# Issuing the two loads of VO from ScalarE's queue instead of SyncE's in a fused attention and expert kernel

## The chip, the cores and the metric

The kernel runs on one core of a Trainium2 chip. The metric is the device time in microseconds of one launch. Before the change it is 564.97 us, the median of three runs (564.06 to 565.33).

## What is computed

The input `x` is (4, 512, 128). It is normalised along its last axis, and three things are added up: `x` itself, a multi-head attention and a top-1 mixture of experts, both taken of the normalised tokens.

```python
xn = _layernorm(x, axis=-1)
# attention: 16 heads, rank 64, dim 128
xq = einsum('btd,hrd->bthr', xn, Q)
xk = einsum('bud,hrd->buhr', xn, K)
attn = softmax(einsum('bthr,buhr->bthu', xq, xk) / sqrt(dim), axis=3)
a = einsum('bthu,bud,hde->bte', attn, xn, VO)
# experts: 8 of them, 2048 tokens, capacity int(1.25 * 2048 / 8) = 320
combine, dispatch = top1_gate(tokens, wg, capacity)
h = relu(einsum('ecm,emf->ecf', dispatched, w1) + b1)
f = combined(einsum('ecf,efm->ecm', h, w2) + b2)
return x + a + f
```

`VO` is (16, 128, 128) in fp32, one 128x128 matrix for each head: 16 x 128 x 128 x 4 bytes, 1.05 MB.

## The kernel before, in words

Batches times heads make 64 steps, in 16 quads of four heads (`Step`, `steps`). Each engine runs the same list of parts, `one(quad, k)`, written as a software pipeline: in the turn of head `n`, TensorE makes the scores of head `n`, the row maxima of head `n + 1`, the products with the tokens of head `n - 1`, the output products with `VOp` of head `n - 2` (L1071) and the query and key projection of head `n + 4` (L1102 to L1104). Between the parts of the first quad stand one-time parts: the scales of the layer norm, the transposes of the other batches, the router's logits (L1124, L1125), the places of the tokens. The experts are worked through after three quads, and the other quads follow.

Products of fp32 accuracy are made from high and low parts. A projection is evicted by ScalarE as its high part (L704), and VectorE makes the low part (L867, semaphore `lo_ok`). SyncE then copies these halves from SBUF to SBUF into the four layout tiles of a head, `q_hh`, `k_hl`, `q_ml` and `k_1h` (L335 to L345): per pair of heads some twelve copies of 128 KB. SyncE also loads `w_cur`, the projection weights of a later head (`load_w`, L326), from the second turn on. All these DMAs are issued by SyncE, one after another and in the order in which its program lists them; nothing but that order says which goes first. TensorE waits for each tile by its own semaphore (`q_hh_in`, `w_in` and so on).

At the start SyncE issues the loads of `x` (four, `acc`), `Q` and `K` (`qk_raw`) and `wg`. VectorE takes the statistics of a batch when it has landed (L764), in the order of its program: those of batch 1 stand ahead of its first work on the weights (`w_low`, L790). ScalarE takes the square root of the first batch's variance (`root`, L625), which is its first computation, and its next is `w_high(0)` (L630), for which TensorE must have transposed the first weights. `before.py` lets SyncE then run turns -4 and -3 (twelve layout copies of heads 0 and 1), then the two loads of `VO` (L426, L427), then turns -2 to 0: in turn -2 the copies of `q_hh` and `q_ml` for head 2 and `load_w` of head 4, in turn -1 (behind `lo_ok` of head 3) ten more copies and loads.

The first load of `VO`, to `VOp`, brings each head's matrix to 16 x 128 columns of a tile whose rows are 129 wide. The second, to `vo0`, a part of `hidden_buf`, brings row 0 of every head to all 128 partitions, also 1 MB in SBUF. GpSimd waits for both (`vo_in` of 32), subtracts one from the other (L536), and sets the last column; TensorE waits for that (`vo_ok`) only ahead of its first output product (L1071), in turn 2. GpSimd's own DMAs, `load_tokens` (`xa_cur`, L524), go out through a queue of their own, q0 in the profile; SyncE's are in q1.

Of the kernel before, what the change touches and what calls it, by code (L numbers as in the profile page):

```python
# [33 lines left out]
def attention_and_experts(nc, x, Q, K, VO, wg, w1, b1, w2, b2, out):  # L34
    B, T, D = x.shape
    H, R, _ = Q.shape
# [27 lines left out]
    with ctx:  # L64
        def sb(name, shape, dt=fp32):
            return ctx.enter_context(nc.sbuf_tensor(name, shape, dt))
# [4 lines left out]
        def sem(name):  # L71
            return ctx.enter_context(nc.semaphore(name))
# [15 lines left out]
        VOp = sb("VOp", [D, H, D + 1])  # L88
# [37 lines left out]
        vo0 = hidden_buf[:, 0:H * D].rearrange("p (h d) -> p h d", h=H)  # L126
# [39 lines left out]
        vo_in = sem("vo_in")  # L166
# [145 lines left out]
        def _(sp):  # L312
# [7 lines left out]
            def load_w(s):  # L320
                if not s.at_least(8):
                    sp.wait_ge(w_ok, 2)
                if s.at_least(6):
                    sp.wait_ge(proj_made, s.n - 1)
                w = W[:, :, :, :, :].rearrange("d g i s e -> d (g i) (s e)")
                sp.dma_start(w_cur[s.par][:, :, :].rearrange("d s e -> d (s e)").bitcast(fp32),  # L326
                             w[:, bass.ds(s.h, 1), :].rearrange("d o f -> d (o f)").bitcast(fp32))\
                  .then_inc(w_in[s.par], 16)
# [4 lines left out]
            def lay_out_queries(s, half, made):  # L333
                for to in halves:
                    sp.dma_start(q_hh[s.slot][to, :].bitcast(fp32), hi_part(made)[halves[half], :].bitcast(fp32)).then_inc(q_hh_in[s.slot], 16)  # L335

            def lay_out_low_queries(s, half, made):
                sp.dma_start(q_ml[s.slot][R:P, :].bitcast(fp32), lo_part(made)[halves[half], :].bitcast(fp32)).then_inc(q_ml_in[s.slot], 16)

            def lay_out_keys(s, half, made):  # L340
                for to, part in zip(halves, (hi_part(made), lo_part(made))):
                    sp.dma_start(k_hl[s.slot][to, :].bitcast(fp32), part[halves[half], :].bitcast(fp32)).then_inc(k_hl_in[s.slot], 16)

            def lay_out_keys_again(s, half, made):
                sp.dma_start(k_1h[s.slot][R:P, :].bitcast(fp32), hi_part(made)[halves[half], :].bitcast(fp32)).then_inc(k_1h_in[s.slot], 16)  # L345

            def one(quad, k):
                s, a3, a4, a6 = Step(quad, k), Step(quad, k + 3), Step(quad, k + 4), Step(quad, k + 6)
                if a4.real():

                    if k == -4:

                        q, keys = Step(0, 0), Step(0, 1)
                        sp.wait_ge(hi_ok, 1)
                        lay_out_queries(q, 0, q)
                        sp.wait_ge(lo_ok, 2)
                        lay_out_keys(q, 0, keys)
                        lay_out_low_queries(q, 0, q)
                        lay_out_keys_again(q, 0, keys)
                        lay_out_queries(keys, 1, q)  # L360
                        lay_out_keys(keys, 1, keys)
                        lay_out_low_queries(keys, 1, q)
                        lay_out_keys_again(keys, 1, keys)
                    elif k == -3:
                        pass
                    elif k % 2 == 0:
                        sp.wait_ge(lo_ok, a4.n + 1)
                        lay_out_queries(a4, 0, a4)
                        lay_out_low_queries(a4, 0, a4)
                    elif s.real():  # L370
                        sp.wait_ge(scores_made, s.n * 2 + 2)
                        lay_out_queries(a4, 1, a3)
                        lay_out_low_queries(a4, 1, a3)
                        sp.wait_ge(lo_ok, a4.n + 1)
                        lay_out_keys(a3, 0, a4)
                        lay_out_keys(a4, 1, a4)
                        lay_out_keys_again(a3, 0, a4)
                        lay_out_keys_again(a4, 1, a4)
                    else:
                        sp.wait_ge(lo_ok, a4.n + 1)  # L380
                        lay_out_keys(a3, 0, a4)
                        lay_out_keys_again(a3, 0, a4)
                        lay_out_queries(a4, 1, a3)
                        lay_out_low_queries(a4, 1, a3)
                        lay_out_keys(a4, 1, a4)
                        lay_out_keys_again(a4, 1, a4)
                if a6.real() and a6.at_least(4):
                    load_w(a6)
# [32 lines left out]
                        load_w2(e + 1, 1 - q)  # L421


            for k in range(-4, -2):
                one(0, k)
            sp.dma_start(VOp[:, :, 0:D], VO.rearrange("h d e -> d h e")).then_inc(vo_in, 16)  # L426
            sp.dma_start(vo0[:, :, :], VO[:, 0:1, :].rearrange("h o e -> o h e").to_broadcast([D, H, D])).then_inc(vo_in, 16)  # L427
            for k in range(-2, 1):
                one(0, k)

            sp.wait_ge(const_step, 1)
# [190 lines left out]
        def _(act):  # L622
            def root(part, t0, t1):
                act.wait_ge(var_ok, part + 1)
                act.activation(ln[:, 1, t0:t1], ln[:, 0, t0:t1], ACT.Sqrt).then_inc(std_ok, 1)  # L625


            def w_high(j):
                act.wait_ge(w_made, j + 1)
                act.activation(W[:, j // 2 * 4:j // 2 * 4 + 4, j % 2, 0, :], WT[j][:, :].rearrange("d (g e) -> d g e", g=4),  # L630
                               ACT.Copy).then_inc(w_hi_ok, 1)
# [9 lines left out]
                act.activation(w1_hi[q], w1_cur[:, :], ACT.Copy).then_inc(w1_hi_ok, 1)  # L641

            root(0, 0, NT)
            w_high(0)
            w_high(1)
            high_tokens(0)
# [572 lines left out]
```

## Time and profile before

| what | value |
|---|---|
| time, median of 3 runs | 564.97 us |
| span of the profiled execution | 563.8 us |
| TensorE busy | 533.5 us, 95% |
| VectorE busy | 473.5 us, 84% |
| ScalarE busy | 411.0 us, 73% |
| GpSimd busy | 95.5 us, 17% |
| DMA, queue q1, share of 16 engines | 54.3% |

The profile is of one execution. It gives the span, from the first to the last recorded instruction, and no time of its own for the launch around it; the median of the runs is 1.2 us above the span. Busy shares are means over the whole span. Times in the rows below are microseconds from the start of the span. The granted clock of TensorE (PEclk) is given as a part of 2.4 GHz: 1.00 is 2.4 GHz, 0.50 is 1.2 GHz.

### The profile page before, as it was taken

The page shows a single profiled execution, that of the slowest core. Times are in us where ns is not written, and L with a number is a line of the kernel's source. Part 1 is how long each engine was busy: PE and PEld are TensorE (multiplying, and loading weights), DVE is VectorE, ACT ScalarE, POOL GpSimd, SP SyncE. Part 2 cuts the span into 40 slices and gives each one's busy share as a digit, 9 for nine tenths or more (in the row PEclk, how much of TensorE's full clock was granted, in tenths as well). Part 3 has the DMA queues.
Part 4 walks back from the last instruction along what each step waited for, and adds up shares of the span by engine and source line. Part 5 has one row for each costly group of instructions (what it writes and reads, how often), then busy time and mean ns, then how long its engine had stood idle before and what let it go on. Part 6 is the DMA issues. An engine that isn't in the chain of part 4 may idle for free.

```text
span 563.8 us, 10988 instructions
## 1 busy us (share of the span) xinstructions
PE 533.5 (95%) x2761; PEld 442.2 (78%) x2761; DVE 473.5 (84%) x830; ACT 411.0 (73%) x745; POOL 95.5 (17%) x114
## 2 busy tenths in 40 slices
PE   3649999999999999999999999999999999999996
PEld 3438788887998888888888888888888888888884
DVE  6745899997655999999999999999999999999983
ACT  2734788884213888888888888888888888888885
POOL 6330787001211845000000020000000110000000
PEclk9676999999999999999999999999999999999999
DMA  5796866563555566555555565555555655555600
GB/s 149 188 234 165 186 170 164 123 149 92 151 140 147 161 162 155 126 123 121 122 122 128 130 167 130 130 125 123 121 124 121 164 124 122 124 130 130 147 22 19
DMA packets 63861, 76.59 MB, mean 136 GB/s; under 512 B 8896, under 2 KB 36576, under 8 KB 63840
## 3 DMA queue, kind: packets, MB, share of 16 engines
q1 hardware_dynamic: 62176, 72.14, 54.3%
q0 software_dynamic: 1664, 4.20, 2.3%
q8 instruction: 9, 0.15, 0.1%
q14 instruction: 12, 0.10, 0.1%
HBM read 11.29 MB, written 4.72 MB: 28 GB/s over the span
## 4 chain that ended last, share of the span: by engine, by line
PE 91%; DVE 3%; DMA 3%; SPq 1%; issue 1%; ACT 1%; ACTq 0%
PE M L1014 10%; PE OUT L1042 10%; PE SC L1027 10%; PE OUT L1041 10%; PE SC L1028 10%; PE OUT L1043 10%; PE OUT L1071 10%; PE OUT L1102 3%; PE OUT L1103 3%; PE OUT L1104 3%; PE OUT L1168 2%; PE M L1168 2%; DMA w_cur<-W 2%; PE M L1087 1%; DMA qk_raw<-in_L_attn_K 1%; PE SC L1157 1%
## 5 line engine op out<-in xcount | busy, mean ns | idle before, releaser
L823 DVE TENSOR_REDUCE negmax<-M 128x1 fp32r<-128x512 f32 x256 | 170.2, 685 | 33.7 <-PE M L1014 30.1
L668 ACT ACTIVATE probs<-SC 128x1024 f32<-128x1024 f32 x128 | 133.2, 1041 | 73.2 <-PE SC L1028 73.2
L832 DVE TENSOR_TENSOR p_lo<-probs,p_hi 128x1024 fp32r<-128x1024 f32 x128 | 155.3, 1213 | 2.0 <-ACT p_hi L677 1.9
L677 ACT ACTIVATE p_hi<-SC 128x1024 fp32r<-128x1024 f32 x128 | 133.9, 1046 | 0.0
L1014 PE MATMUL M<-k_hl,q_hh 128*128 128x512 f32 x256 | 98.9, 428 | 5.1 <-DMA k_hl<-lo_made 3.8
L1027 PE MATMUL SC<-q_hh,k_hl 128*128 128x512 f32 x256 | 101.5, 397 | 0.2 <-issue 0.2
L1028 PE MATMUL SC<-q_ml,k_1h 128*128 128x512 f32 x256 | 101.0, 395 | 0.0
L1042 PE MATMUL OUT<-p_hi,xa_cur 128*128 128x512 f32 x252 | 99.9, 396 | 0.0
L1041 PE MATMUL OUT<-p_hi,xa_cur 128*128 128x512 f32 x252 | 99.5, 395 | 0.0
L1043 PE MATMUL OUT<-p_lo,xa_cur 128*128 128x512 f32 x252 | 99.3, 394 | 0.0
L661 ACT ACTIVATE y_sb<-OUT,rden 128x128 f32<-128x128 f32 x256 | 80.3, 374 | 2.7 <-DVE rden L839 2.6
L1071 PEld LDWEIGHTS OUT<-VOp,o_sb 128*128 128x128 f32 x512 | 66.9, 191 | 6.3 <-ACT o_sb L684 1.1
L1071 PE MATMUL OUT<-VOp,o_sb 128*128 (+1 forms) x512 | 67.5, 275 | 0.7 <-ACT o_sb L684 0.7
L1014 PEld LDWEIGHTS M<-k_hl,q_hh 128*128 128x128 f32 x256 | 49.0, 193 | 16.0 <-issue 4.4
L1028 PEld LDWEIGHTS SC<-q_ml,k_1h 128*128 128x128 f32 x256 | 48.7, 190 | 11.2
L1041 PEld LDWEIGHTS OUT<-p_hi,xa_cur 128*128 128x128 f32 x252 | 47.3, 188 | 11.6 <-issue 0.3
L1027 PEld LDWEIGHTS SC<-q_hh,k_hl 128*128 128x128 f32 x256 | 49.1, 192 | 9.1 <-issue 0.6
L1043 PEld LDWEIGHTS OUT<-p_lo,xa_cur 128*128 128x128 f32 x252 | 47.3, 188 | 11.2
L1042 PEld LDWEIGHTS OUT<-p_hi,xa_cur 128*128 128x128 f32 x252 | 47.3, 188 | 10.6
L684 ACT ACTIVATE o_sb<-OUT 128x512 f32<-128x512 f32 x63 | 37.7, 598 | 24.4 <-PE OUT L1043 24.2
L867 DVE TENSOR_TENSOR lo_made<-OUT,hi_made 128x512 fp32r<-128x512 f32 x60 | 41.5, 691 | 8.9 <-ACT hi_made L704 7.0
L861 DVE TENSOR_TENSOR acc<-acc,y_sb 128x512 f32 (+1 forms) x64 | 42.9, 671 | 1.5 <-ACT y_sb L661 1.5
(168 smaller groups left out, 564.6 us busy)
## 6 DMA issues: line engine op xcount, KB each, us to landing
q_hh<-hi_made SPq DMA_DIRECT2D x124, 128.0 KB, 2.3
k_hl<-hi_made SPq DMA_DIRECT2D x62, 128.0 KB, 2.3
k_hl<-lo_made SPq DMA_DIRECT2D x62, 128.0 KB, 2.4
q_ml<-lo_made SPq DMA_DIRECT2D x62, 128.0 KB, 2.4
k_1h<-hi_made SPq DMA_DIRECT2D x62, 128.0 KB, 2.4
w_cur<-W SPq DMA_DIRECT2D x60, 128.0 KB, 2.0
w_cur<-in_L_ffn_w SPq DMA_DIRECT2D x16, 256.0 KB, 3.0
xa_cur<-xa POOLq DMA_DIRECT2D x8, 256.0 KB, 2.6
```

The costliest lines, as they stand in the source:

```text
L661: last = act.activation(y_sb[:, n, :], OUT[half][:, c:c + D], ACT.Copy, scale=rden[:, n:n + 1])
L668: act.activation(probs[half][:, :], SC[half][:, :], ACT.Exp, scale=SCALE)
L677: act.activation(p_hi[s.par][:, half * 2:half * 2 + 2, :].rearrange("p n t -> p (n t)"), SC[half][:, :], ACT.Exp, scale=SCALE).then_inc(p_ ...
L823: dve.tensor_reduce(negmax[s1.par][:, j % 2, j // 2 * 32:j // 2 * 32 + 1], M[j % 2][:, :], AX.X, ALU.max, negate=True).then_inc(max_ok, 1)
L832: dve.tensor_tensor(lo, probs[half][:, :], hi.bitcast(fp32), ALU.subtract).then_inc(p_lo_ok, 1)
L1014: pe.matmul(M[j % 2][:, :], q_hh[s1.slot][:, j * P:(j + 1) * P], k_hl[s1.slot][:, :], start=True, stop=True).then_inc(m_made, 1)
L1027: pe.matmul(o, k_hl[s.slot][:, key], q_hh[s.slot][:, :], start=True, stop=False)
L1028: last = pe.matmul(o, k_1h[s.slot][:, key], q_ml[s.slot][:, :], start=False, stop=True)
L1041: pe.matmul(o, xa_cur[:, 0, u, :], p_hi[before.par][:, u, :], start=u == 0, stop=False)
L1042: pe.matmul(o, xa_cur[:, 1, u, :], p_hi[before.par][:, u, :], start=False, stop=False)
L1043: last = pe.matmul(o, xa_cur[:, 0, u, :], p_lo[before.par][:, u, :], start=False, stop=u == NT - 1)
L1071: last = pe.matmul(OUT[n // 2][:, c:c + D + 1], o_sb[s2.par][:, n * P:(n + 1) * P], VOp[:, bass.ds(s2.h, 1), :].rearrange("d o e -> d (o e ...
```

## The change

The two `dma_start` of `VO` leave SyncE's program, where they stood between turns -3 and -2, and go into ScalarE's, behind `root(0, 0, NT)` and ahead of `w_high(0)`. Sources, destinations, sizes and the semaphore are the same, and no wait is added.

```diff
@@ sync
-            for k in range(-4, -2):
-                one(0, k)
-            sp.dma_start(VOp[:, :, 0:D], VO.rearrange("h d e -> d h e")).then_inc(vo_in, 16)
-            sp.dma_start(vo0[:, :, :], VO[:, 0:1, :].rearrange("h o e -> o h e").to_broadcast([D, H, D])).then_inc(vo_in, 16)
-            for k in range(-2, 1):
+            for k in range(-4, 1):
                 one(0, k)
@@ scalar
             root(0, 0, NT)
+            act.dma_start(VOp[:, :, 0:D], VO.rearrange("h d e -> d h e")).then_inc(vo_in, 16)
+            act.dma_start(vo0[:, :, :], VO[:, 0:1, :].rearrange("h o e -> o h e").to_broadcast([D, H, D])).then_inc(vo_in, 16)
             w_high(0)
```

## Rows read from the trace of the kernel before

**Rows 1.** The page, part 1: busy us, share of the span, instructions of each engine

```profile
PE 533.5 (95%) x2761; PEld 442.2 (78%) x2761; DVE 473.5 (84%) x830; ACT 411.0 (73%) x745; POOL 95.5 (17%) x114
```

**Rows 2.** Chain that ended last, 0 to 62 us: start us, us, what

```profile
30.48 8.83 DMA w_cur<-W
...
50.82 0.80 PE M L1014
...
52.99 0.25 PE M L1014
...
56.70 0.70 DVE lo_made L867
...
58.81 0.23 PE SC L1027
...
59.71 0.89 PE OUT L1071 x8
```

**Rows 3.** Timeline, PE, 32 to 48 us: start, us, line, xcount [idle before <-releaser]

```profile
32.04 0.31 PE L1087 MATMUL M<-ident_r,negmax 128*33 128x128 f32 x2 [0.78 <-DVE negmax L823]
...
39.45 0.77 PE L1102 MATMUL OUT<-xp,w_cur 128*128 128x512 f32 x1 [7.10 <-DMA w_cur<-W]
...
40.87 0.21 PE L1124 MATMUL OUT<-wg_r,xp 128*128 128x16 f32 x1
...
47.34 0.35 PE L1125 MATMUL OUT<-wg_r,xp 128*128 128x8 f32 x1
```

**Rows 4.** Timeline of SyncE's queue, 22 to 32 us

```profile
22.68 0.84 SPq L426 DMA_DIRECT2D VOp<-in_L_attn_VO  x1
23.57 1.61 SPq L427 DMA_DIRECT2D hidden_buf<-in_L_attn_VO  x1
25.22 4.58 SPq L335 DMA_DIRECT2D q_hh<-p_hi  x2
...
30.48 0.64 SPq L326 DMA_DIRECT2D w_cur<-W  x1
```

**Rows 5.** DMA issues of the whole run: KB each, median us from issue to landing

```profile
k_hl<-hi_made SPq DMA_DIRECT2D x62, 128.0 KB, 2.3
...
w_cur<-W SPq DMA_DIRECT2D x60, 128.0 KB, 2.0
...
hidden_buf<-in_L_attn_VO SPq DMA_DIRECT2D x1, 1024.0 KB, 13.1
```

**Rows 6.** DMA packets by queue, MB, share: from 26, 28, then 31, one us each

```profile
q1 hardware_dynamic: 153, 0.31, 102.1%
...
q1 hardware_dynamic: 357, 0.19, 71.4%
...
q1 hardware_dynamic: 295, 0.15, 50.2%
q0 software_dynamic: 50, 0.15, 36.9%
```

**Rows 7.** Windows: stretch, us, PE, PEld, DVE, ACT, POOL busy, PEclk, DMA share, GB/s

```profile
8.00:9.00 1.00, 0.43 (x2) 0.47 (x3) 0.88 (x4) 0.00 (x0) 0.47 (x1) 1.00 1.19 283
...
17.00:18.00 1.00, 0.00 (x0) 0.00 (x0) 0.97 (x7) 0.00 (x0) 0.00 (x0) 1.00 0.95 205
...
39.40:47.70 8.30, 8.25 (x36) 7.99 (x37) 0.69 (x1) 1.97 (x2) 1.71 (x3) 0.50 0.71 167
```

**Rows 8.** Timeline of ACT, DVE and PE before the first head, 6 to 21 us

```profile
6.42 0.20 ACT L625 ACTIVATE ln<-ln 128x4 f32<-128x4 f32 x1 [4.39 <-DVE ln L774]
...
9.36 0.87 DVE L764 BATCH_NORM_STATS2 stats<-acc 128x6 f32<-128x128 f32 x4 [0.48 <-DMA acc<-in_L_attn_x]
9.69 0.60 ACT L630 ACTIVATE W<-OUT 128x512 fp32r<-128x512 f32 x1 [3.06 <-PE OUT L969]
...
19.00 1.19 PE L1014 MATMUL M<-k_hl,q_hh 128*128 128x512 f32 x2 [3.80 <-DMA k_hl<-lo_made]
...
20.30 1.28 DVE L823 TENSOR_REDUCE negmax<-M 128x1 fp32r<-128x512 f32 x2
```

## The prediction

> **What bounds the kernel now.** I read the page first, then the chain that ended last, then the timeline of the stretch where the chain leaves TensorE. TensorE is busy for 533.5 us of the span of 563.8 [rows 1], so a change at the start can only win idle time of TensorE, or slow time of its clock, and whatever it wins there stays won to the end, because behind the first two heads TensorE hardly waits. The chain shows where such time lies: one piece of 8.83 us is a DMA, a load of `w_cur` issued at 30.48 [rows 2]. TensorE ends its last work before it at 32.04 + 0.31 = 32.35, then stands still for 7.10 us until 39.45, and the projection of head 4 (L1102) is released by that load [rows 3]. The load moves 128 KB and takes 2.0 us in the median of the run, here over four times that [rows 5]. So the stretch is bound by a late transfer, and the question is what made it late.
>
> SyncE's queue answers that. The two loads of VO are issued at 22.68 and 23.57, 0.84 and 1.61 us; the two copies of `q_hh` behind them need 4.58 us from 25.22 on; only then, at 30.48, comes `w_cur` [rows 4]. The second load of VO takes 13.1 us to land, until 23.57 + 13.1 = 36.7 [rows 5]. The packets say why. From 26 to 27 us the queue is full of the first load, 0.31 MB in 1 us; from 28 to 29 the second runs alone at 0.19 MB, 357 packets at a share of 71.4% [rows 6]. At these paces the loads hold the queue for 1.05 / 0.31 = 3.4 and 1.05 / 0.19 = 5.5 us, longer where others share, and everything issued behind them waits.
>
> **The change part by part.** *What leaves SyncE.* At 22.68 SyncE goes straight to turn -2: three copies and `w_cur`, four issues. Behind nothing but copies they go out at the copies' pace: 128 KB at 205 GB/s [rows 7] is 0.64 us each, so `w_cur` is issued by about 25.3 and lands 2.0 us later at about 27.3. Even with 2 us of backlog that is 29.3, three us ahead of 32.35. The ten copies of turn -1 wait for `lo_ok` of head 3 and are then needed only for head 2, behind the logits. What is late next at 32.35 is therefore nothing that I can see: the wait of 7.10 us goes whole.
>
> *What the clock gives back.* From 39.40 to 47.70 TensorE runs at a granted 0.50, which is 1.2 GHz [rows 7], after it had stood still from 32.35. Without that stand it should arrive with 2.4 GHz. Three terms follow. The projection at 1.2 GHz takes 40.87 - 39.45 = 1.42 us [rows 3]; matmuls of 512 columns at 2.4 GHz follow each other at 0.23 [rows 2], three are 0.69, a gain of 0.73. The 32 matmuls of the logits start from 40.87 to 47.34 [rows 3]: 6.47 / 31 = 0.209 us each. No row has them at 2.4 GHz. The nearest is L1071, with a full weight load and 129 columns, 0.89 / 8 = 0.111 [rows 2]; the gain is 31 x 0.098 = 3.0. Its bounds are 0, if the pace were not the clock's, and 3.2, if it halves; I take 3.0, because row L1071 also loads a full set of weights for each matmul. Behind that, up to the low part of head 5 at 56.70 + 0.70, the chain has TensorE from 50.82 to 52.99 + 0.25 = 53.24 [rows 2], 2.4 us; half of it, 1.2, is the upper bound and 0 the lower (VectorE's own row maxima could fill it). I take 0.7, as VectorE's maxima lie between those matmuls.
>
> *What comes to ScalarE.* Two issues behind L625. It starts at 6.42; the issues take 0.84 + 1.61 by SyncE's rows, to 8.87, and ScalarE's next work starts at 9.69 after 3.06 us of idling for TensorE [rows 4, 8]. That leaves 0.8 us for setting up the addresses: cost 0. If the queue is full, an issue is held; the first of SyncE's copies behind both loads lost 4.58 - 2 x 0.6 = 3.4 us that way. That is the upper bound, and no third DMA stands behind them on ScalarE, so I stay at 0.
>
> *What the moved data meet.* The first data come about 2 us after the issue, at about 8.4. Two things are then under way or soon to come. SyncE's first loads still move 0.28 MB from 8 to 9 [rows 7]. In the row for 31 to 32 two queues of different engines share evenly, 0.15 MB each [rows 6]; so up to 0.9 us is lost on the rest of `x`. Batch 1 is what counts, because VectorE's statistics wait for it at 9.36 and its work on the weights stands behind them [rows 8]. K is nearly home by then. Between 0 and 0.6 us; I take 0.2.
>
> The Trainium skill (DMA: Bandwidth & Descriptors, Queues, rings and completion order) says that each DMA engine takes turns between the queues that have work for it; by that rule the loads of VO take half from whatever SyncE has under way. The trace agrees, in the evenly shared microsecond above.
>
> Then the first layout copies, from 14.5 on, the last needed of which lands at 19.00 [rows 8]. The first load of VO is through at 8.4 + 3.4 + 0.9 = 12.7. The second, at its pace alone of 0.19, would be at 12.7 + 5.5 = 18.2, so some 0.5 MB of it still flows when the copies begin to move at about 15.6. At an even share the copies have 0.1 MB per us until about 18.8, have moved 0.33 of the 0.52 MB that the first maxima need, and are done at 19.7 instead of 18.1: 1.6 us late. VectorE can only take the maxima from 20.30 on, and the product that it needs starts at 19.00 and takes half a us [rows 8], so 0.8 of this is covered, and 0.8 is paid. The lower bound is 0 (VO at the pace of its first load would be done by 16.5), the upper 2.3 (VO as slow as it was before, 28 to 36). I take 0.8.
>
> *GpSimd.* Its subtraction for `VOp` comes earlier by the same change, and nobody waits for it before turn 2. Cost 0; its cover is some 20 us.
>
> **The sum.** 7.10 + 0.73 + 3.0 + 0.7 = 11.5 won, 0.2 + 0.8 = 1.0 paid: 10.5 us. The span is 563.8, and the median is 1.2 above it; from the median, 564.97 - 10.5 = 554.4. The bounds of the terms give 552.8 (7.10 + 0.73 + 3.2 + 1.2, nothing paid) to 556.5 (7.10 + 0.73 + 3.0, 2.3 paid).
>
> **The rivals.**
> *The clock is not held.* The logits are narrow, 16 and 8 columns, and in the trace a TensorE busy for 8.25 of 8.30 us with them stayed at 0.50 [rows 7]. If they let it fall from 2.4 GHz too, 3.0 + 0.7 is lost: 558.1, or between. Against it: they last only 3.5 us then, and wide matmuls stand on both sides.
> *The start pays more.* ScalarE is held by a full queue (3.3) and the copies lose 2.3 instead of 1.0: 559.0. For it: SyncE was held behind the same loads. Against: nothing is issued behind them here.
> *Only the issue is saved.* The transfers would cost the kernel the same elsewhere, and 0.84 + 1.61 = 2.5 us of SyncE's time is all: 562.5. Against it: the data move 14 us earlier, into a stretch in which the rows show the queue's engines partly free.
> The Trainium skill (DMA: Bandwidth & Descriptors, Issuing engines are not separate DMA queues) holds that issuing from more engines saves only the time of the issue; by it this is the case to expect. The trace so far speaks against its use here, since the order in SyncE's queue, not the bandwidth, made `w_cur` late.
> *Nothing moves.* Another transfer of turns -2 and -1, or `xa_cur`, takes over the wait at 32.35: about 565. Against: each has microseconds in hand.
> *Slower.* ScalarE is held until the loads have landed, not until they are issued. 7.26 + 13.1 + 0.9 = 21.3 instead of 9.69 for L630, and all behind it, TensorE at 1.2 GHz included, follows: 11.6 and some clock lost against 11.5 won, about 566. It decides from a start of L630 at 9.69 + 11.5 = 21.2 on. Against: SyncE's issue of the second load was free again at 25.2, long before landing.
>
> **How the numbers follow.** Forecast 0.66; clock 0.11; start 0.10; issue only 0.04; nothing moves 0.04; slower 0.05. The time is the forecast's, 554.4. The range runs from 552.6, just below the best sum, to 558.2, which takes in the clock's case, and leaves out some 0.2. A measurement can tell about 0.2%, 1.1 us, from no change: faster 0.91, same 0.04, slower 0.05.
>
> **What would show it.** In the changed profile `w_cur` is issued near 25 and lands before 30; L1102 starts within 1.5 us of the shift's matmuls (L1087), with no DMA before it; the logits follow at about 0.11 each with a PEclk of 1.00; L630 starts at 9.7 to 10; the first L1014 comes at 19.5 to 21. The step is wrong if L1102 still waits for a DMA, if the logits run at 0.21, or if ScalarE idles or issues beyond 11 us.

## The result, and the profile after

The changed kernel takes 558.21 us (median of 4 runs, 557.63 to 558.63), the kernel before, run beside it, 565.11; the ratio is 0.9883, with a 95% interval from 0.9868 to 0.9898. That is 6.9 us won. The forecast was 554.4 and 10.5 us won, with a range from 552.6 to 558.2; the time lies a hundredth of a microsecond above the range. The profiled execution has a span of 556.4 us against 563.8, 7.4 us less: where both numbers are known the time is 1.8 us above the span (558.25 and 556.4), so by estimate the profiled execution of the kernel before took 565.6, some 0.5 above its median, and the rows below overstate the gain by as much. Line numbers of the changed kernel are two to four lower than those of before: the first maxima are L1012, the projection L1100 to L1102, the logits L1122 and L1123.

The wait of 7.10 us is gone. In SyncE's queue and on TensorE, after:

```profile
23.62 0.60 SPq L338 DMA_DIRECT2D q_ml<-p_hi  x1
24.27 0.59 SPq L326 DMA_DIRECT2D w_cur<-W  x1
```

```profile
22.95 1.19 PE L1012 MATMUL M<-k_hl,q_hh 128*128 128x512 f32 x2 [7.56 <-DMA k_hl<-lo_made]
...
34.97 0.31 PE L1085 MATMUL M<-ident_r,negmax 128*33 128x128 f32 x2 [0.78 <-DVE negmax L821]
...
35.12 0.45 PE L1100 MATMUL OUT<-xp,w_cur 128*128 128x512 f32 x1
```

`w_cur` is issued at 24.27 instead of 30.48 [rows 4], and L1100 starts right behind the shift's matmuls, with no wait in brackets, where L1102 of before had 7.10 us [rows 3]. But the first maxima, the row maxima of the first head's scores, start at 22.95 instead of 19.00 [rows 8], after 7.56 us of idling for `k_hl`. In its first 62 us the chain of the changed kernel has that as its longest piece (columns as in [rows 2]):

```profile
7.39 2.95 ACTq L641
...
16.57 6.29 DMA k_hl<-lo_made
...
35.28 0.28 PE OUT L1100
...
36.02 0.01 PE OUT L1122
...
39.38 0.12 PE OUT L1123
...
39.53 0.30 DVE logits L889
...
49.19 0.70 DVE lo_made L865
```

The copy of `k_hl` is issued at 16.57 (before: 16.39) and takes 6.29 us to land; its kind takes 2.3 in the median [rows 5]. The logits run from 36.02 to 39.50, 0.11 us each instead of 0.209. The low part of head 5 ends at 49.89, before at 57.40.

The DMA packets by queue, from 16, 17 and 18 us on, one us each; q10 is ScalarE's queue, q1 SyncE's:

```profile
q10 hardware_dynamic: 220, 0.11, 39.0%
...
q10 hardware_dynamic: 5, 0.00, 0.8%
...
q10 hardware_dynamic: 449, 0.22, 74.6%
q1 hardware_dynamic: 56, 0.10, 29.1%
```

SyncE had issued six copies by 18.5, the first at 14.65. Not one packet of them moves before 18.25, although from 17 to 18 the engines are as good as idle. The second load of VO moves in fits: 0.11, 0.00 and 0.22 MB per us here, 0.29 from 13 to 14; its last packets move at 19 to 20.

And the clock, in windows of the changed kernel (columns as in [rows 7]):

```profile
36.00:39.40 3.40, 3.40 (x34) 3.40 (x32) 2.29 (x4) 2.03 (x3) 0.00 (x0) 1.00 0.35 90
39.50:46.50 7.00, 6.34 (x15) 4.55 (x16) 5.03 (x13) 3.28 (x4) 1.21 (x4) 0.52 0.92 254
46.50:49.90 3.40, 3.22 (x15) 2.19 (x14) 3.15 (x4) 1.92 (x5) 0.53 (x2) 0.99 0.60 133
```

TensorE has 2.4 GHz through the logits, busy 3.40 of 3.40 us, and loses it right behind them: a mean of 0.52, which is close to 1.2 GHz, over the next 7 us.

The account, by TensorE's chain, predicted and measured:

| term | predicted, us | measured, us |
|---|---|---|
| wait for `w_cur` | +7.10 | +7.10 |
| projection of head 4, 1.42 to 0.74 | +0.73 | +0.68 |
| from there to VectorE's first gating instruction | +3.0 | +3.35 |
| from that to the low part of head 5, 9.67 to 10.36 | +0.7 | -0.69 |
| start, end of the shift's matmuls 32.35 to 35.28 | -1.0 | -2.93 |
| sum | 10.5 | 7.51 |

VectorE's first gating instruction, which copies the logits, is the first row here in the kernel before and the second in the changed one. From it to the low part of head 5 it was 57.40 - 47.73 = 9.67 and became 49.89 - 39.53 = 10.36; from the projection's end to it, 47.73 - 40.87 = 6.86 became 39.53 - 36.02 = 3.51:

```profile
47.73 0.29 DVE L891 COPY logits<-OUT 128x128 f32<-128x128 f32 x1 [5.30 <-PE OUT L1125]
...
39.53 0.29 DVE L889 COPY logits<-OUT 128x128 f32<-128x128 f32 x1 [1.18 <-PE OUT L1123]
```

On the chain, 7.51 instead of 10.5, two terms carry the miss: the start (1.9 us worse) and the stretch behind the logits (1.4 us worse). The medians differ by 6.9; most of the remaining 0.6 is the 0.5 named above.

### The profile page after: what moved, and what is told of

The parts are those of the page before. It is cut to its first block, busy times and chain, and to the rows that moved or that the text cites. A ratio compares the mean times of both kernels' runs of the same rounds, so it can differ in the third digit from the quotient of the medians.

```text
span 556.4 us, 10988 instructions
## 1 busy us (share of the span) xinstructions
PE 529.7 (95%) x2761; PEld 438.3 (79%) x2761; DVE 473.7 (85%) x830; ACT 411.3 (74%) x746; POOL 95.2 (17%) x114
## 4 chain that ended last, share of the span: by engine, by line
PE 92%; DVE 3%; DMA 2%; ACTq 1%; issue 1%; ACT 1%; SPq 0%
PE M L1012 11%; PE SC L1025 11%; PE OUT L1040 11%; PE OUT L1039 11%; PE SC L1026 10%; PE OUT L1041 10%; PE OUT L1069 10%; PE OUT L1100 3%; PE OUT L1101 3%; PE OUT L1102 3%; PE OUT L1166 2%; PE M L1166 2%; PE M L1085 1%; DMA k_hl<-lo_made 1%; PE SC L1155 1%; PE SC L1157 1%
## 5 line engine op out<-in xcount | busy, mean ns | idle before, releaser
L1012 PE MATMUL M<-k_hl,q_hh 128*128 128x512 f32 x256 | 98.3, 426 | 9.4 <-DMA k_hl<-lo_made 7.6
L1012 PEld LDWEIGHTS M<-k_hl,q_hh 128*128 128x128 f32 x256 | 48.6, 192 | 20.3 <-issue 8.1
L520 POOL DMA_DIRECT2D xa_cur<-xa x8 | 6.1, 757 | 226.0 <-PE M L1085 217.8
```

Of the source, the lines that this page charges most:

```text
L1012: pe.matmul(M[j % 2][:, :], q_hh[s1.slot][:, j * P:(j + 1) * P], k_hl[s1.slot][:, :], start=True, stop=True).then_inc(m_made, 1)
```

## Experiments

All are shown as edits of the changed kernel, with `...` for what is left out, and each ratio is to the kernel before, run on the same chip. e2_split and e4_late were built from the kernel before, and their rows have its line numbers. The changed kernel's own is 0.9883 [0.9868, 0.9898].

### The price of the start: no loads at all (e0_none)

```diff
-            act.dma_start(VOp[:, :, 0:D], ...)
-            act.dma_start(vo0[:, :, :], ...)
...
+            pool.memset(VOp[:, :, 0:D], 0.0).then_inc(vo_in, 16)
+            pool.memset(vo0[:, :, :], 0.0).then_inc(vo_in, 16)
             pool.wait_ge(vo_in, 32)
```

> Neither load of VO is issued at all; GpSimd fills both tiles with zeros where it waited for them, so the attention's output product is left out of the result. All theories: nothing collides, first maxima at 18 to 19.2, projection of head 4 right behind the shift at 31.5 to 32.7. It gives the price of the front in the changed kernel: 554.5 to 556, against 558.2, if the first layout copies are what the changed kernel pays for. If it comes within 1 us of the changed kernel, the loss is somewhere else.

Measured: 554.71 us, 0.9817 [0.9792, 0.9843]; first maxima at 18.44, shift of head 1 at 31.33. So the loads cost the changed kernel 3.5 us, and the start is where they cost it: its shift of head 1 comes at 34.97, 3.6 us later. No other run took less, so this is the floor as far as these runs go. The sum of the prediction without its 1.0 us for the start would be 553.4: even with nothing in the way 1.3 us are missing, and its low part of head 5 ends at 46.88, 10.2 us after the gating began at 36.70, where the prediction had 9.67 - 0.7 = 9.0.

### Which queue, and which load

**The same time, SyncE's queue (e1_sp_early):**

```diff
             sp.dma_start(wg_sb[:, :], wg).then_inc(wg_in, 16)
+            sp.dma_start(VOp[:, :, 0:D], ...).then_inc(vo_in, 16)
+            sp.dma_start(vo0[:, :, :], ...).then_inc(vo_in, 16)
@@ scalar
-            act.dma_start(VOp[:, :, 0:D], ...)
-            act.dma_start(vo0[:, :, :], ...)
```

> Both loads of VO go back to SyncE, but behind its load of wg, so at the same time as in the changed kernel (about 6.6 us), in SyncE's own queue. Theory A (the hardware queues are served in the order of issue, so that SyncE's copies move nothing until the second load has been fed through, whichever engine issued it): the first L1014-type matmul (first row maxima) starts at 22.3 to 23.5 as in the changed kernel (22.95), ScalarE's first weight eviction is back at 9.7, and the time is 557.5 to 558.5. Theory B (the two queues get into each other's way; in one queue the loads flow without gaps and end by 16.5): the first maxima at 20 to 21, 556 to 557. Theory C (the engines are shared evenly between two queues, as predicted; in one queue the copies get nothing before the loads are through): first maxima later than 22.95, and a time of 558 or more.

Measured: 558.53 us, 0.9887 [0.9867, 0.9907]; first maxima at 23.26, ScalarE's first eviction at 9.25. The same as the changed kernel within the intervals. Which of these two engines issues makes no difference at the same moment. B falls; A and C both allow it.

**One load each way (e2_split):**

```diff
             act.dma_start(VOp[:, :, 0:D], ...).then_inc(vo_in, 16)
-            act.dma_start(vo0[:, :, :], ...).then_inc(vo_in, 16)
@@ sync, between turns -3 and -2
+            sp.dma_start(vo0[:, :, :], ...).then_inc(vo_in, 16)
```

> Only the first load (VOp) stays on ScalarE behind the root; the second (vo0) is issued by SyncE where it was before the change, ahead of turn -2. Theory A, with the second load as the one that holds the copies: first maxima back at 19.0 (18.8 to 19.5), ScalarE's first eviction at 9.7, and the load of w_cur late again behind vo0, landing at 32 to 36 instead of 39.3: 556 to 560. Theory C (an even share with whatever is under way): the first maxima also at 19.0 because VOp is done at 12.5, so this run does not tell A from C there; if the first maxima stay at 22 or later, it is not the second load, and both A and C fall.

Measured: 562.36 us, 0.9958 [0.9943, 0.9972], two us above the range. The mechanism held: first maxima at 17.96, and the wait for `w_cur` is back:

```profile
17.96 1.19 PE L1014 MATMUL M<-k_hl,q_hh 128*128 128x512 f32 x2 [3.70 <-DMA k_hl<-lo_made]
...
36.23 0.77 PE L1102 MATMUL OUT<-xp,w_cur 128*128 128x512 f32 x1 [4.82 <-DMA w_cur<-W]
```

The first load alone does the start no harm; the second does. The size was missed because the clock goes with the stand of 4.82 us: the granted clock is 0.50 from 35 on, and the logits start 0.209 us apart, as in the kernel before.

**The other order (e7_swap):** the two lines on ScalarE exchanged.

```diff
-            act.dma_start(VOp[:, :, 0:D], ...)
             act.dma_start(vo0[:, :, :], ...)
+            act.dma_start(VOp[:, :, 0:D], ...)
```

> The changed kernel with the two issues on ScalarE in the other order: vo0 (2048 pieces of 512 B from 16 rows) first, VOp second. Theory D (the feeding of small pieces slows once SyncE issues beside it, from 14.65 on; before that it goes at 0.29 MB per us): vo0 is through at 13, VOp at 16.5, first maxima at 19.5 to 21, 555.5 to 557. Theory A (copies get nothing until everything ahead has been fed; vo0 is slow in itself): VOp is fed behind vo0, both end no earlier than before, first maxima at 22 to 24, 558 to 559.

Measured: 562.1 us, 0.9952 [0.993, 0.9974], first maxima at 24.45. D falls: the load of `vo0` slows down long before SyncE issues its first copy at 14.92. A comes nearest; the time is three us above what it gave. Part of that is the clock: it falls in the midst of the logits, and from the first logit to the low part of head 5 it is 15.9 us, 1.8 more than in the changed kernel. Packets by queue from 11, 13, 16 and 18 us on:

```profile
q10 hardware_dynamic: 320, 0.16, 59.1%
...
q10 hardware_dynamic: 81, 0.04, 16.2%
...
q10 hardware_dynamic: 194, 0.32, 101.8%
...
q10 hardware_dynamic: 75, 0.15, 74.5%
q1 hardware_dynamic: 44, 0.07, 33.7%
```

At 13 the load of `vo0`, alone, is down to 0.04 MB per us. From 16 to 17 `VOp` flows at full pace and SyncE's copies, issued from 14.92 on, get nothing. Their first packets move between 17.5 and 17.75, and at 18 the two queues share.

### What makes the second load slow

**Whole rows of 8 KB (e3_rows):** other data for `vo0`, contiguous in HBM.

```diff
-            act.dma_start(vo0[:, :, :], VO[:, 0:1, :].rearrange("h o e -> o h e").to_broadcast([D, H, D]))
+            act.dma_start(vo0[:, :, :].rearrange("d h e -> d (h e)"),
+                          VO.rearrange("h (a b) e -> (h a) (b e)", b=H))
```

> As the changed kernel, but the second load, of the same 1 MB to the same tile, reads whole rows of 8 KB instead of 16 broadcast pieces of 512 B for each partition. Row 0 of every head is thus not what is subtracted: that part of the computation is left out. If the form of the load (2048 small pieces) is what holds the copies: first maxima at 19.0 to 20.5 and 555 to 556.5. If it is the 1 MB as such: the load moves at 0.29 to 0.31 MB per us, is through at 16, and the first maxima come at 20 to 21, 556 to 557. If neither (anything in ScalarE's queue holds SyncE's): 22.5 to 23.5, 558.

Measured: 555.33 us, 0.9834 [0.9809, 0.9859], first maxima at 19.67. Same number of bytes, same queue, 2.9 us less.

**One row of 8 KB for all (e9_row):**

```diff
+    vo_row = nc.dram_tensor("vo_row", [1, H * D], fp32, kind="Internal").ap()
...
+            act.dma_start(vo_row.rearrange("o (h e) -> (o h) e", h=H), VO[:, 0:1, :].rearrange("h o e -> (h o) e")).then_inc(vo_row_in, 16)
             root(0, 0, NT)
             act.dma_start(VOp[:, :, 0:D], ...).then_inc(vo_in, 16)
+            act.wait_ge(vo_row_in, 16)
-            act.dma_start(vo0[:, :, :], VO[:, 0:1, :]...)
+            act.dma_start(vo0[:, :, :].rearrange("d h e -> d (h e)"), vo_row.to_broadcast([D, H * D])).then_inc(vo_in, 16)
```

> The changed kernel, but the 16 rows of vo0 are first put together in one row of 8 KB in HBM (a DMA of 8 KB, issued by ScalarE ahead of its root), and the second load then brings that row to all partitions in pieces of 8 KB. All is computed. If the number of small pieces holds the copies: as e3_rows, first maxima at 19.5 to 20.3 and 555 to 556.5. If it is that every partition reads the same 8 KB of HBM: first maxima at 22 to 23.5 and 558.

Measured: 556.16 us, 0.9839 [0.9812, 0.9866], first maxima at 19.86. Packets from 14 to 15 us:

```profile
q10 hardware_dynamic: 53, 0.43, 103.1%
```

That all partitions read the same 8 KB is not what is slow.

**The same 512 B pieces from places 1 KB apart (e11_pitch):** as e9_row, but `vo_row` is [H, 2 * D] and its rows stand 1 KB apart.

```diff
+            act.dma_start(vo_row[:, 0:D], VO[:, 0:1, :].rearrange("h o e -> (h o) e")).then_inc(vo_row_in, 16)
...
-            act.dma_start(vo0[:, :, :], VO[:, 0:1, :]...)
+            act.dma_start(vo0[:, :, :], vo_row[:, 0:D].rearrange("(o h) e -> o h e", o=1).to_broadcast([D, H, D])).then_inc(vo_in, 16)
```

> As e9_row, with the 16 rows put together at a pitch of 1 KB, so that the second load is again 2048 pieces of 512 B, but no longer from 16 places that lie 64 KB apart. If the pieces make it slow: as the changed kernel, the load not through before 18, first maxima at 22 to 23.5, 558. If it is the 16 places 64 KB apart: the load moves at 0.29 MB per us, through by 16.5, first maxima at 19.5 to 21, 555.5 to 556.7.

Measured: 556.51 us, 0.9861 [0.9843, 0.9879]. Packets by queue from 15 to 16 us, here and in the changed kernel:

```profile
q10 hardware_dynamic: 569, 0.29, 115.7%
```

```profile
q10 hardware_dynamic: 312, 0.16, 93.9%
```

The packets are of the same size, 0.29 / 569 MB and 0.16 / 312 MB, 0.51 KB each, but 569 of them move in the microsecond instead of 312, and the load is through by 17. So neither the number of small pieces nor the shared source makes the load slow in this queue, but 16 sources that lie 64 KB apart, read by all partitions. That `vo_row` is another tensor than `VO` is not it: e3_rows reads `VO` itself at 0.45 MB per us from 14 to 15. (The first maxima at 20.70 no longer wait for a DMA there but for VectorE.)

The Trainium skill (DMA: Bandwidth & Descriptors, Latency and other measured facts) says that copies between HBM tensors lose bandwidth when their rows lie a large power of two apart, 512 KiB and more, and that padding the pitch by a few KiB brings it back. The trace shows something of the kind for this load into SBUF at a pitch of 64 KB, 0.00 to 0.22 MB per us from 14 us on against 0.29, but not in every queue: the next experiment reads the same places from GpSimd's at 0.27. So the pitch alone does not make it slow. The two queues differ in the form of the load, packets of 0.51 KB against 4 KB; that this is what counts beside the pitch was not tested.

### What holds the copies back: another kind of queue (e15_pool)

```diff
-            act.dma_start(vo0[:, :, :], ...).then_inc(vo_in, 16)
@@ gpsimd, ahead of low_tokens(0, 0, NT)
+            pool.dma_start(vo0[:, :, :], ...).then_inc(vo0_in, 16)
...
-            pool.wait_ge(vo_in, 32)
+            pool.wait_ge(vo_in, 16)
+            pool.wait_ge(vo0_in, 16)
```

> The changed kernel with the second load (vo0 as it is, 2048 pieces of 512 B) issued by GpSimd, whose queue is another kind (software), ahead of its first work on the tokens. If the copies are held because the two hardware queues are fed in one order: the copies start within 1.5 us of their issue although vo0 still flows, and first maxima come at 19 to 21. If whatever is under way holds the others: first maxima at 22 to 24, 558 to 560.

Measured: 557.11 us, 0.9877 [0.9858, 0.9896], first maxima at 20.95, within what the first theory gave. But its reason is not met. Windows (columns as in [rows 7]) and packets by queue from 15 and from 16.25 us on:

```profile
14.00:15.00 1.00, 0.74 (x4) 0.26 (x2) 1.00 (x3) 0.82 (x2) 0.00 (x0) 1.00 1.05 279
15.00:16.00 1.00, 0.00 (x0) 0.00 (x0) 0.99 (x2) 1.00 (x3) 0.00 (x0) 1.00 1.03 270
```

```profile
q0 software_dynamic: 66, 0.27, 103.0%
...
q0 software_dynamic: 20, 0.06, 80.0%
q1 hardware_dynamic: 6, 0.01, 15.4%
```

The load flows at 0.27 to 0.28 MB per us from GpSimd's queue, and SyncE's copies, issued from 14.01 on, get nothing before 16.25, 2.2 us later. So it is not only a common order of the two hardware queues: a full-pace load from a queue of another kind holds them too. They come earlier here, and that load ends earlier, at 17 to 18 instead of 19 to 20. What in the path keeps them back was not settled.

### Where the clock went

The place of the fall is not the same in every profile, with the same 32 logits. In the changed kernel, e0_none, e4_late and e15_pool the granted clock falls 0.4 to 0.9 us behind the logits; in e1_sp_early, e3_rows, e7_swap, e9_row, e11_pitch and e14_row_sp it falls in their midst, 1.1 to 2.8 us after the first (read in steps of half a us). What is lost in the logits is then won behind them, so the two stretches have to be taken together:

| run (times of the timeline) | first to last logit, start to start, us | first logit to the end of the low part of head 5, us |
|---|---|---|
| before | 6.47 | 16.52 |
| changed | 3.38 | 14.02 |
| e1_sp_early | 4.68 | 14.30 |
| e9_row | 4.95 | 14.27 |
| e14_row_sp | 5.46 | 15.85 |

**Wide matmuls among the narrow ones (e6_wide):**

```diff
                         last = pe.matmul(o[:, 0:E], xp[:, t // NT, 1, tok], both[:, 0:E], start=False, stop=True)
+                        if t % 4 == 2:
+                            for _ in range(2):
+                                pe.matmul(M[0][:, :], W[:, 0, 0, 0, :], xp[:, 0, 0, :], start=True, stop=True)
```

> The changed kernel with eight more matmuls of 512 columns strewn between those of the logits (two behind every fourth tile), whose results nobody reads: 8 x 0.23 = 1.9 us of added work. If the narrow matmuls of the logits let the clock fall (as the fall at 39.5 in the changed kernel suggests): granted clock 1.00 up to the low part of head 5, and that stretch, 10.4 us from the first gating instruction on VectorE, takes 8.7 to 9.3; the time is within 1 us of 558.2 plus 0.5. If the fall comes from elsewhere (the waits behind the logits): the stretch stays at 10 us or more, and the time is 559.5 to 560.5.

Measured: 559.82 us, 0.9924 [0.9902, 0.9945], 1.6 above the changed kernel. Six of its nine times lie between 558.9 and 559.9 and three between 562.2 and 563.0; the rows are of one that took 562.89, and no trace shows the others. They have neither theory's pattern: the clock falls in the midst of the logits, and the stretch behind them is short (44.46 to 53.38, 8.9 us) because it has risen again.

```profile
35.90:37.30 1.40, 1.40 (x13) 1.32 (x12) 1.40 (x2) 1.40 (x3) 0.00 (x0) 0.98 0.40 117
37.30:47.30 10.00, 9.88 (x34) 8.19 (x33) 3.43 (x11) 0.58 (x2) 0.33 (x1) 0.50 0.68 184
47.30:53.40 6.10, 5.32 (x23) 3.96 (x23) 5.54 (x8) 5.21 (x8) 1.69 (x7) 0.99 0.31 66
```

In this execution eight wide matmuls did not keep the clock. That they moved the fall does not follow, as it comes in the midst of the logits in six profiles without them.

**A quarter of the logits (e12_logits4):** `range(TILES)` becomes `range(4)` in the loop of the logits.

```diff
-                    for t in range(TILES):
+                    for t in range(4):
```

> The changed kernel with the logits of 4 of 16 token tiles only (8 matmuls instead of 32); the others are left out, and the router works on what the bank held. If the 3.5 us of narrow matmuls make the clock fall: the granted clock stays at 1.00 from 30 to 50, the stretch from the first gating instruction on VectorE to the end of the low part of head 5 takes 8.9 or less instead of 10.4, and the time is 2.6 (matmuls) + 1.4 (clock) = 4.0 less than 558.2, so 553.7 to 554.7. If the waits make it fall: the clock is at 0.50 for some 7 us all the same, and 555.2 to 556.2.

Measured: 557.85 us, 0.9896 [0.9864, 0.9929]; above both ranges, by 3.2 and 1.7 us. Windows:

```profile
33.00:38.60 5.60, 4.82 (x26) 3.54 (x25) 4.95 (x7) 5.49 (x7) 0.98 (x3) 1.00 0.64 165
38.60:41.86 3.26, 0.02 (x2) 0.01 (x1) 3.05 (x11) 2.16 (x3) 0.50 (x2) 1.00 0.54 116
43.00:46.00 3.00, 3.00 (x9) 2.35 (x8) 1.91 (x3) 1.94 (x2) 0.00 (x0) 0.50 0.96 290
```

With 8 narrow matmuls instead of 32 the clock is still 1.00 up to 41.86, 5.7 us after the first of them. In the ten profiles with 32 that start at 2.4 GHz, and in e6_wide, it fell 1.1 to 4.4 us after the first. So the long narrow run does bring the fall forward. But TensorE then stands from 38.6 to 41.86, and the clock falls behind that stand. It stands because VectorE starts on the logits only at 38.86, right behind the low part of head 4, and needs 2.3 us for the gating before it takes the maxima. In the changed kernel that start is at 39.53, and VectorE had then waited 1.18 us for the logits: it is next in line, little more than a microsecond behind. So 2.6 us less of TensorE's work won nothing that these times can tell: the median is 0.4 lower, but the five lie between 556.54 and 561.27, and the ratio is not below the changed kernel's.

### Better places

**Later in SyncE's queue (e4_late):** both loads between turns -1 and 0.

```diff
-            for k in range(-4, 1):
+            for k in range(-4, 0):
                 one(0, k)
+            sp.dma_start(VOp[:, :, 0:D], ...).then_inc(vo_in, 16)
+            sp.dma_start(vo0[:, :, :], ...).then_inc(vo_in, 16)
+            for k in range(0, 1):
+                one(0, k)
@@ scalar
-            act.dma_start(VOp[:, :, 0:D], ...)
-            act.dma_start(vo0[:, :, :], ...)
```

> Both loads on SyncE, but behind turn -1, that is behind w_cur and all layout copies of heads 2 and 3, and ahead of turn 0. Theories A and C alike: nothing collides with the first copies (first maxima at 19.0), nothing stands ahead of w_cur (projection of head 4 at 32.4 to 33), VO lands by 42 and GpSimd is ready by 47, ahead of the first output product: 554.5 to 556, 2 to 3.5 us faster than the changed kernel. If GpSimd's subtraction becomes late, TensorE waits at the first output product (L1069-type), and the time is 556 to 559.

Measured: 562.31 us, 0.9973 [0.9956, 0.9989]: three us above even the worse case. The start is free (first maxima at 18.25, no wait at the projection), but most of it is lost again: some 2 us are left against the kernel before, by the medians. GpSimd's rows, then TensorE's and VectorE's:

```profile
44.28 4.70 POOL L536 TENSOR_TENSOR VOp<-VOp,hidden_buf 128x2048 f32<-128x2048 f32 x1 [19.19 <-DMA hidden_buf<-in_L_attn_VO]
...
49.17 0.42 POOL L563 TENSOR_TENSOR r<-onehot,first_slot 128x128 f32<-128x128 bf16 x1
```

```profile
49.32 1.13 PE L1071 MATMUL OUT<-VOp,o_sb 128*128 128x129 f32 x8 [1.32 <-issue]
52.51 0.71 PE L1014 MATMUL M<-k_hl,q_hh 128*128 128x512 f32 x1 [2.06 <-DVE negmax L823]
...
51.66 0.25 DVE L906 RECIPROCAL rows<-rows 128x16 f32<-128x16 f32 x1 [4.83 <-POOL rows L555]
```

GpSimd waits 19.2 us for the loads and then subtracts for 4.7 us, and its part of the gating, which stands behind that in its program, comes late too: VectorE waits 4.83 us for it and takes the next maxima only then. TensorE waits 1.32 us at the first output product and 2.06 for those maxima, and its clock falls again there, to 0.50 from 53 to 56. The expectation had seen the first of these waits and not the second. Up to turn -3 this program is that of the kernel before, and yet its first maxima come at 18.25 and not at 19.00: the starts of two executions differ by that much without an edit that could cause it.

**8 KB rows in SyncE's queue (e14_row_sp):** e9_row with both loads issued by SyncE behind `wg`.

```diff
             sp.dma_start(wg_sb[:, :], wg).then_inc(wg_in, 16)
+            sp.dma_start(VOp[:, :, 0:D], ...).then_inc(vo_in, 16)
+            sp.wait_ge(vo_row_in, 16)
+            sp.dma_start(vo0[:, :, :].rearrange("d h e -> d (h e)"), vo_row.to_broadcast([D, H * D])).then_inc(vo_in, 16)
@@ scalar
+            act.dma_start(vo_row.rearrange("o (h e) -> (o h) e", h=H), ...).then_inc(vo_row_in, 16)
             root(0, 0, NT)
-            act.dma_start(VOp[:, :, 0:D], ...)
-            act.dma_start(vo0[:, :, :], ...)
```

> As e9_row (row of 8 KB), but both loads issued by SyncE behind wg instead of by ScalarE, so that ScalarE is not held for 3.5 us. If ScalarE's hold costs something: L630's successor at 9.0 to 9.7 instead of 10.9, first copies 0.5 to 1 us earlier, 555 to 556. If VO still flows when the copies come, as the loads end at 15.5 in both: first maxima at 19.3 to 20 all the same, and the time equals e9_row within 0.5 us.

Measured: 555.89 us, 0.9847 [0.9826, 0.9868], first maxima at 18.84, ScalarE back at 9.21. The start is better by 1.0 us than in e9_row; the times agree within their intervals. Of the kernels that compute all, these two have the lowest medians, some 2 us below the changed kernel and 1.2 to 1.5 above the kernel without the loads; e11_pitch is within their intervals.

## Why the prediction was right and where it was wrong

*The bound and the wait: right.* The load of `w_cur` was late because VO stood ahead of it, and the wait went whole; nothing else took its place at the projection. That was the largest term, 7.10 of 11.5.

*The projection and the logits: right in size, in part by luck.* 0.68 and 3.35 for 0.73 and 3.0. L1071 with its full weight load was the right row to price the narrow matmuls at 2.4 GHz by: 0.11 us each. That all 32 of them had 2.4 GHz is so in this profile and not in e1_sp_early, which has the same time; what holds for both, within 0.3 us, is the sum with the stretch behind.

*The start: wrong, in the step "what the moved data meet"; 1.0 us predicted, 2.93 measured.* Two sentences failed. "At an even share the copies have 0.1 MB per us": they had nothing until 18.25. The row from which the share was taken, 31 to 32 us of before, showed GpSimd's queue beside a slow load in SyncE's. It does not carry over: a load at full pace left SyncE's copies nothing (e7_swap, e15_pool), and in the changed kernel neither did a load that was down to 0.11 and 0.00 MB per us. The kernel before had shown the first of these: GpSimd's two loads of `xa_cur`, issued from 24.36 on, moved no packet before 28.75, while the first load of VO ran at 0.28 to 0.31 MB per us up to 28, and took 8.4 and 9.7 us to land; that kind takes 2.6 in the median.

```profile
24.36 1.67 POOL L524 DMA_DIRECT2D xa_cur<-xa  x2 [0.62 <-DMA k_1h<-hi_made]
...
DMA to landing us min/median/max: 8.4/9.1/9.7
```

The step's own sum does not come out either: at 0.1 MB per us the 0.52 MB of copies need 5.2 us from 15.6 on and are done at 20.8, 2.7 us late and not 1.6. And "at its pace alone of 0.19, would be at 18.2": the load was through only after 19, in fits, for a reason that the prediction had not looked for, its 16 sources 64 KB apart. The row of 0.19 MB at a share of 71.4% [rows 6] had it in view: a queue that is alone and leaves a quarter of the engines unused is not limited by the engines. The first maxima were 3.95 us late. Of that VectorE covered 0.5, not 0.8: its first reduction moved from 20.30 to 23.75, as the product it waits for takes 0.78 us and not half a us. Another 0.5 was made up later, and the 2.93 that is left lies beyond the bound of 2.3 that the copies had been given.

The Trainium skill (DMA: Bandwidth & Descriptors, Queues, rings and completion order) says that a DMA engine takes turns between the queues that have work for it. The traces agree once both queues move packets (e7_swap from 18 us on) and do not show it before: there, from 16 to 17, with copies issued in one queue and a load at full pace in the other, only the load moved.

*ScalarE: the size was off, the cost small here, in part by luck.* The second issue took 2.95 us instead of 1.61, so the next eviction started at 10.39 instead of 9.69. It is the place behind another load that makes an issue long: in e7_swap the load of `vo0`, first, took 0.46, and `VOp`, second, 3.51. VectorE's next low part of the tokens was only 0.2 late, because ScalarE's next steps had idle time between them. But in this execution `K` had landed earlier than in that of the kernel before, and TensorE's transposes, for which ScalarE's eviction waits, began at 7.84 instead of 8.56:

```profile
8.56 1.94 PE L969 MATMUL OUT<-ident,qk_raw 128*128 128x128 f32 x8 [8.56 <-DMA qk_raw<-in_L_attn_K]
...
7.84 1.94 PE L967 MATMUL OUT<-ident,qk_raw 128*128 128x128 f32 x8 [7.84 <-DMA qk_raw<-in_L_attn_K]
```

By estimate the eviction could have started at 7.84 + (9.69 - 8.56) = 8.97, so the issue held ScalarE for 1.4 us. It is paid little here because the copies were held until 18.25 anyway; e14_row_sp, without that hold, has its first maxima 1.0 earlier than e9_row. The loss expected from `x` did not come.

*The stretch behind the logits: wrong in sign, +0.7 predicted and -0.69 measured.* The prediction let TensorE arrive with 2.4 GHz and keep it. Its rival said that the narrow matmuls may lose it, and gave it 0.11. It came in part: the logits themselves still ran fast, and the stretch behind ran at 0.52. With the logits the prediction had 3.0 + 0.7 = 3.7, and 3.35 - 0.69 = 2.66 came. Even with the clock kept, its upper bound of 1.2 was too high: of the 2.4 us that it took as slow, the kernel before had 2.4 GHz from 52.5 on (granted clock 0.54 from 52.0 to 52.5, then 1.00). e12_logits4 shows that with fewer logits the fall comes later. What of the logits brings it stays open.

*The rivals.* "The start pays more" came by its second half, the copies, not by ScalarE. "Only the issue is saved" falls: 2.5 us of issue, 6.9 us won; and in e1_sp_early SyncE issues both loads itself, and as much is won. "Slower" and "nothing moves" did not come.

## What to carry to other kernels

A DMA that nobody waits for for 20 us can still be the one on the critical path, by what stands behind it in its queue; to move it, look not only at the queue that it leaves but at whatever is issued before it is through, in any queue, and do not take the share that two other queues had in one microsecond for the share that yours will have. A load that leaves part of the engines unused while it is alone (here 0.19 MB per us at 71.4%) may gain more by another form than by another place: here one row of 8 KB instead of 16 places 64 KB apart, 0.43 MB per us and 2 us of the time. And when TensorE stops waiting, ask how near the next engine is behind it: here VectorE was 1.2 us behind.

## What the runs showed of the hardware that was not expected

A copy of 128 KB that was issued while a load of 1 MB was under way in another queue moved its first packet late: 2.2 us after its issue beside GpSimd's load at 0.27 MB per us (e15_pool), 2.6 to 2.8 beside ScalarE's (e7_swap, 14.92 to 17.5 or later), and 3.6 in the changed kernel (14.65 to 18.25), where the load was down to 0.11 and 0.00 MB per us. With nothing under way it was about 1.1 (e0_none: first copy issued at 14.01, first packet after 15.1). A load in 512 B pieces from 16 places 64 KB apart, read by all 128 partitions, ran at 0.20 to 0.29 MB per us for some two microseconds and then at 0.00 to 0.22 (changed kernel, e7_swap); the same pieces 1 KB apart held 0.29, and the same 16 places read from GpSimd's queue, in packets of 4 KB, held 0.27. And TensorE, busy for 3.40 of 3.40 us with matmuls of 16 and 8 columns, lost 2.4 GHz right behind them (changed kernel), or, in other profiles, in their midst with no stand between (e1_sp_early, e9_row).
